# Two heads per turn in the score maxima of the last two query tiles

## The diff under test

For query tiles 2 and 3, two units of one head each make one turn: both score matmuls go into two banks, then both mask matmuls follow. A group's 11 units become 7 turns, of which 4 are pairs. The turns are issued beside seven of the ten score units instead of beside each, four turns (five units) of group 1 are issued ahead of the first score unit instead of six units, and the places of three transposes among group 0's maxima are renumbered.

```diff
+def max_turns(c):
+
+    units = max_units(c)
+    return [units[n:n + 1] for n in range(3)] + [units[n:n + 2] for n in range(3, len(units), 2)]
+
+
+MAX_TURNS_AT = [0, 1, 3, 4, 6, 7, 9]
...
-        def pe_max(pe, c, unit):
-
-            i, r0, n = unit
-            width = (i + 1) * P
-            bank = X.pe_take(pe, (c, unit))
-            heads = bank[:, 0:n * width].rearrange("p (h k) -> p h k", h=n)
-            pe.matmul(heads, qT[:, c, i * P:(i + 1) * P], kz[:, HG * c + r0:HG * c + r0 + n, 0:width],
-                      start=True, stop=False)
-            pe.matmul(heads[:, :, i * P:width], ident16[:, :], mask16[:, :].unsqueeze(1).to_broadcast([P, n, P]),
-                      start=False, stop=True).then_inc(X.filled, 1)
+        def pe_max(pe, c, turn):
+
+            banks = []
+            for i, r0, n in turn:
+                width = (i + 1) * P
+                heads = X.pe_take(pe, (c, (i, r0, n)))[:, 0:n * width].rearrange("p (h k) -> p h k", h=n)
+                pe.matmul(heads, qT[:, c, i * P:(i + 1) * P], kz[:, HG * c + r0:HG * c + r0 + n, 0:width],
+                          start=True, stop=False)
+                banks.append(heads[:, :, i * P:width])
+            for (i, r0, n), out in zip(turn, banks):
+                pe.matmul(out, ident16[:, :], mask16[:, :].unsqueeze(1).to_broadcast([P, n, P]),
+                          start=False, stop=True).then_inc(X.filled, 1)
...
-                later = {2: ("kT", 2), 4: ("qT", 2), 8: ("kT", 3)}
-                for n, unit in enumerate(max_units(0)):
-                    pe_max(pe, 0, unit)
+                later = {1: ("kT", 2), 3: ("qT", 2), 5: ("kT", 3)}
+                for n, turn in enumerate(max_turns(0)):
+                    pe_max(pe, 0, turn)
...
                 next_max(3)
                 pe_mT(pe, 0)
-                next_max(3)
+                next_max(1)
...
-                        next_max(2 if u == NU - 1 else 1)
+                        if u in MAX_TURNS_AT:
+                            next_max(1)
```

More of the change, by code:

```diff
@@ L1214, in _ @@
                 M.wait_read(pe, ("kT again", 0))
-                later = {2: ("kT", 2), 4: ("qT", 2), 8: ("kT", 3)}
-                for n, unit in enumerate(max_units(0)):
-                    pe_max(pe, 0, unit)
+                later = {1: ("kT", 2), 3: ("qT", 2), 5: ("kT", 3)}
+                for n, turn in enumerate(max_turns(0)):
+                    pe_max(pe, 0, turn)
                     if n in later:
                         pe_columns(pe, [later[n]])
-                ahead = iter([(c, unit) for c in range(1, NG) for unit in max_units(c)])
+                ahead = iter([(c, turn) for c in range(1, NG) for turn in max_turns(c)])
                 def next_max(n):
-                    for c, unit in islice(ahead, n):
-                        if unit == max_units(c)[0]:
+                    for c, turn in islice(ahead, n):
+                        if turn == max_turns(c)[0]:
                             M.wait_read(pe, ("qT", c))
-                        pe_max(pe, c, unit)
+                        pe_max(pe, c, turn)
                 next_max(3)
                 pe_mT(pe, 0)
-                next_max(3)
+                next_max(1)
                 for c in range(NG):
```

## The program it belongs to

```python
x = x + 0.5 * ffn(layernorm(x))
x = x + attn(layernorm(x))
x = x + 0.5 * ffn(layernorm(x))
# attn, cut to its core:
scores = einsum('bhqd,bhkd->bhqk', q, k) / sqrt(8)
scores = where(causal, scores, -inf)
ctx = einsum('bhqk,bhkd->bhqd', softmax(scores, axis=-1), v)
y = x + ctx @ wo.T
return y + (silu(rms_norm(y) @ w1.T) * (rms_norm(y) @ w3.T)) @ w2.T
```

## Where the time went without the edit

| what | value |
|---|---|
| three runs, median | 171.37 us |
| the profiled execution's own time | 171.66 us |
| span of the profiled core | 170.1 us (cores 168.3 to 170.1) |
| busy: TensorE, weight loads, VectorE, ScalarE, GpSimd | 140.6, 109.2, 101.0, 99.3, 53.4 us |
| maxima: score matmuls (L772), 44 | 18.6 us, 438 ns each |
| maxima: mask matmuls (L774), 44 | 11.2 us, 254 ns each |
| maxima: reductions (L781), 44 | 26.1 us, 637 ns each |
| exponentials (L821), 40 | 22.7 us, 602 ns each |
| share of L772 and L774 in the chain that ended last | 5% and 1% |

### One profiled run, no edit

The page is one execution under the profiler, slowest core; times in us unless marked ns, Lnnn a source line. Parts: engine busy times, 40 slices in busy tenths (PEclk is TensorE's granted clock), DMA queues, the critical chain, the costliest instruction groups (busy, mean ns, idle before and its releaser), DMA issues.

```text
span 170.1 us, 3443 instructions; the slowest of 8 cores (168.3 to 170.1 us)
## 1 busy us (share of the span) xinstructions
PE 140.6 (83%) x957; PEld 109.2 (64%) x961; DVE 101.0 (59%) x228; ACT 99.3 (58%) x221; POOL 53.4 (31%) x80
## 2 busy tenths in 40 slices
PE   5458599429984878998999999986798979999992
PEld 2158399329974664755735655453577967999991
DVE  1498326999574794996957764013237556745452
ACT  0537769334731457968855758762167406899850
POOL 4423369783042459000411412240223324400000
PEclk9978969956995579999999999999569999999999
DMA  5799400000000000000000000000000000000002
GB/s 114 203 299 291 138 6 0 4 0 0 4 0 2 0 0 6 0 0 0 6 0 0 4 0 0 0 4 2 0 0 6 0 0 0 4 0 6 4 2 66
DMA packets 4533, 4.97 MB, mean 29 GB/s; under 512 B 544, under 2 KB 2848, under 8 KB 4512
## 3 DMA queue, kind: packets, MB, share of 16 engines
q1 hardware_dynamic: 4512, 4.70, 9.6%
HBM read 4.43 MB, written 0.26 MB: 28 GB/s over the span
## 4 chain that ended last, share of the span: by engine, by line
PE 59%; ACT 10%; issue 9%; DVE 9%; DMA 7%; SPq 3%; POOL 1%; DVEq 0%; ACTq 0%; POOLq 0%
PE psum L324 14%; PE psum L263 9%; PE psum L812 7%; DMA place<-in_ffn_w 7%; PE psum L844 6%; PE psum L772 5%; ACT wide L757 4%; PE psum L375 3%; PE psum L652 2%; PE psum L332 2%; PE psum L745 2%; PE psum L360 2%; PE psum L694 2%; SPq L948 1%; PE psum L774 1%
## 5 line engine op out<-in xcount | busy, mean ns | idle before, releaser
L324 PE MATMUL psum<-wide,h 128*128 128x256 f32 x224 | 33.1, 295 | 5.7 <-DVE wide L348 5.7
L324 PEld LDWEIGHTS psum<-wide,h 128*128 128x128 f32 x224 | 31.2, 205 | 5.9 <-issue 5.9
L781 DVE TENSOR_REDUCE neg_max<-psum 128x1 f32<-128x384 f32 (+3 forms) x44 | 26.1, 637 | 8.1 <-PE psum L774 7.9
L821 ACT ACTIVATE place<-psum 128x512 f32<-128x512 f32 x40 | 22.7, 602 | 8.9 <-PE psum L812 8.8
L348 DVE TENSOR_TENSOR wide<-g,wide 128x256 fp32r<-128x256 f32 x32 | 13.9, 441 | 13.1 <-ACT g L342 13.0
L832 POOL TENSOR_SCALAR_AFFINE_SELECT place<-place 128x512 f32<-128x512 f32 x16 | 10.0, 635 | 36.0 <-ACT place L821 36.0
L340 ACT ACTIVATE wide<-psum,scales 128x256 fp32r<-128x256 f32 x32 | 15.7, 491 | 6.0 <-PE psum L332 4.6
L772 PE MATMUL psum<-wide,qT 128*128 128x512 f32 (+1 forms) x44 | 18.6, 438 | 0.6 <-ACT qT L751 0.4
L342 ACT ACTIVATE g<-psum,scales 128x256 f32<-128x256 f32 x32 | 15.6, 488 | 5.3 <-DVE wide L348 5.3
L812 PE MATMUL psum<-qT,wide 128*128 128x384 f32 (+2 forms) x64 | 17.7, 355 | 1.0 <-ACT place L821 0.8
L263 PE MATMUL psum<-xT,w 128*128 128x256 f32 x96 | 15.7, 323 | 2.7 <-ACT g L272 1.4
(11 more groups left out here) (114 smaller groups left out, 238.9 us busy)
## 6 DMA issues: line engine op xcount, KB each, us to landing
place<-in_ffn_h SPq DMA_DIRECT2D x4, 512.0 KB, 9.5
place<-in_ffn_w SPq DMA_DIRECT2D x3, 256.0 KB, 5.6
place<-in_attn_w SPq DMA_DIRECT2D x3, 256.0 KB, 7.8
x<-in_x SPq DMA_DIRECT2D x1, 256.0 KB, 3.4
place<-in_attn_qkvo SPq DMA_DIRECT2D x1, 256.0 KB, 10.5
out_x<-x SPq DMA_DIRECT2D x2, 128.0 KB, 2.1
tables<-in_tables SPq DMA_DIRECT2D x1, 162.0 KB, 5.9
half_s<-in_ffn_s SPq DMA_DIRECT2D x1, 64.0 KB, 11.2
```

Source lines behind the costliest of these rows:

```text
L324: pe.matmul(bank, w[:, HI, k, cols], self.b.H[:, j, src, k, dp], start=(k == 0 and dp == HI), stop=False)
L781: v.tensor_reduce(neg_max[:, c % 2, i, r0:r0 + n], seen, AX_X, ALU.max, negate=True).then_inc(X.read["dve"], 1)
L821: act.activation(PT[:, c % 2, u], psum[:, score_bank(n), :], ACT.Exp, scale=SCALE).then_inc(exps, 1)
```

## Measured

The kernel now needs 1.7% more time.

The changed kernel took 173.86 us (median of four runs, 173.27 to 174.49), the kernel before 171.61 us (170.18 to 172.33) beside it: ratio 1.0166, 95% interval 1.0113 to 1.0219, so 1.9 to 3.8 us slower; whether it is slower by more than 2% stays open. The forecast was 170.8 us with a range of 169.2 to 172.3. Runs that another state of the chip disturbed are left out of all ratios.

What follows compares the result with a forecast made beforehand. TensorE was taken to set the pace where the change acts; gains of 0.5 us (change-overs) and 0.5 us (idle hole) against 0.5 us of losses gave -0.5 us of 171.4, so 170.8 us, range 169.2 to 172.3.

Steps and rivals of the forecast that it cites:

- the size of that wait in group 0: In group 0's maxima, a pair can hold VectorE up by some tenths, partly behind ScalarE's copies.
- In the stretch where the change acts TensorE sets the pace: Second group's turns: TensorE busy all 10.80 us, ScalarE 6.95, VectorE 7.17; in the first group's 8.70 us TensorE 7.75.
- 0.2 twice beside the score units: Pairs following at score units 0 and 1: second matmul waits for a bank VectorE holds, about 0.2 us lost, twice.
- 0.1 for ScalarE: Fewer matmuls beside score units 8 and 9 may expose a wait for ScalarE, another 0.1 us or so.
- The prediction's own way to the other side: Three-bank ring: TensorE and VectorE wait 0.15 us at each of 16 pairs, ending at 172.8; slower by over 2%: 0.03.
- the hole at the first exponentials: TensorE idles 0.84 us for the first exponentials; pairs beside score units 0 and 1 fill it, estimated gain 0.5 us.
- a change-over: Mask matmul to full-width matmul: one per pair instead of two, 0.04 to 0.06 us each, about 0.5 us saved.
- the ten that were counted: About 10 pairs fall into the stretch that TensorE bounds, saving 0.04 to 0.06 us each, about 0.5 us.

Runs made afterwards that it cites:

- the first experiments: Three variants of the changed kernel, run together: old order in the turn (ratio to the kernel before 1.0105), pairs in group 0 alone (1.0106), four banks (1.0161).

## Afterwards

### Why the prediction was wrong

**The main cause.** The attention stage, from the first score matmul of the maxima to the transposes behind the attention, took 51.3 us instead of 49.3, and 1.3 us of that arose in the maxima of group 0, because pairs on three banks make TensorE and VectorE take turns. With pairs, TensorE issues two score matmuls into two banks before either gets its mask, and VectorE can take neither until the masks are in. With three banks in rotation the second score matmul of a pair needs the bank of the first unit of the pair before, which VectorE still reads. So VectorE finishes, TensorE then starts a score matmul and two masks, and VectorE waits for them. In the maxima of group 0, where VectorE's reductions and ScalarE's copies run at nearly full load and no score unit fills the gap, the eleven reductions went from one piece of 6.18 us to 7.45 us in pieces, and the stretch from the first score matmul to the copy of the maxima from 7.1 to 8.4 us. Four runs show that it is this. With pairs in group 0 alone the attention stage was 1.27 us longer than before and the kernel took 172.61 us (ratio 1.0106, 1.0052 to 1.0159). With the turns left in place and only the old order inside them (score, mask, score, mask), the stretch was 7.1 us again. With the pairs kept and a fourth bank it was 7.05 us, in both runs that had one: it was the bank, not the order as such.

The Trainium skill, in PSUM — Partial Sum Buffer, The four PSUM rules, says that a matmul's output lies in one bank of 512 float32 columns; the trace agrees in that none of the 44 score matmuls of the maxima is wider (28 of 512 columns, 16 of 384). In this kernel each has a bank to itself until its reduction of 0.55 to 0.69 us is over.

**The step that failed: the size of that wait in group 0.** The prediction began with "In the stretch where the change acts TensorE sets the pace". That is so beside the score units of groups 1 and 2, but in group 0's maxima VectorE set it: its reductions filled 6.18 of the 7.1 us without a break. The wait that pairs bring there was put down to "some tenths, partly behind ScalarE's copies" and then left out of the sum, whose 0.5 us of losses are 0.2 twice beside the score units and 0.1 for ScalarE. It was 1.3 us, and next to nothing was hidden. A pair's cycle there is 72.61 - 71.13 = 1.48 us, while two reductions need 1.29 us in one go and less in a longer run. ScalarE's copies gave no cover either, since TensorE issues their transposes between the pairs: ScalarE waited 0.62 us for the last of them, and the columns of the maxima, which TensorE started 7.9 us after the first score matmul before (74.64 - 66.72), came after 9.2 us (75.48 - 66.28). The prediction's own way to the other side named the ring of three banks and its mechanism, but at 0.15 us for each of 16 pairs, which gave 172.8 us, beyond the range it stated; it was about 0.3 us (1.3 / 4) for each of the four pairs of group 0, and 0.3 us in all for the eleven beside the score units (below).

**A second step that failed: the hole at the first exponentials.** The prediction counted 0.5 us for maxima moved into the 0.84 us in which TensorE idled for the first exponential. The hole only moved: the first group's score units (the score matmuls with keys on the partitions, whose exponentials ScalarE takes) took 8.78 us instead of 8.86. ScalarE, busy for 7.58 of them with its table load, exponentials and copies, sets the end there: TensorE waits 0.18 us for it ahead of the seventh score unit and 0.45 us ahead of the first one of the next group. That stretch began 0.4 us earlier, since one unit fewer stood ahead of it, and that unit was paid for later, in a stretch that TensorE fills: with the same eleven units beside groups 0 and 1, six instead of five fell beside group 2.

**A step that was too small: the placement.** With the old order inside the turns the stage still took 49.72 us against 49.26. These 0.46 us belong to the turns' places. The prediction allowed 0.1 us for a wait for ScalarE where score units 8 and 9 have fewer matmuls beside them. The trace of the change shows such waits (TensorE waits three times instead of once for an exponential, for the same 0.8 us in all) and a longer start of each matmul behind a wait, but the 0.46 us were not taken apart further.

**Steps that held.** A pair does save a change-over: two heads and the next score unit took 0.89 us in pairs (0.47 + 0.13 + 0.29) and 0.95 us in the old order (0.23 + 0.07 + 0.29 + 0.07 + 0.29), so 0.06 us. But seven pairs, not the ten that were counted, stand beside the score units of groups 1 and 2, which TensorE bounds. Where pairs follow at score units 0 and 1 of these groups, the way from the first pair to the third score unit took 2.03 us against 1.80 in the old order: 0.23 us lost, where the prediction had 0.2, twice. On balance the eleven pairs beside score units lost: from the first score unit to the copy of group 2's context the change took 36.1 us, and 35.8 with the old order in the same places.

By stretches the stage gained and lost 1.27 us (group 0's maxima), -0.37 (to the first score unit), 0.48 (to the copy of group 0's context) and 0.63 (to that of group 2's), together +2.0 us, at the lower end of the measured interval (1.9 to 3.8).

**What stays open.** The median ran 2.25 us higher and the ratio says some 2.8 us. What is above 2.0 arose outside the stage. Averaged over cores and runs the spans went from 168.5 (the runs of the kernel before that ran beside the first experiments) to 170.8 us, +2.3; the rest is the distance from that average to the slowest core, 0.8 us before and 1.6 after. By the same average the kernels of the four other runs lie 0.2 to 0.7 us further above the kernel before than their stages do. In the profiled executions the last part, behind the attention, took 53.2 to 54.2 us on the cores before and 52.8 to 55.0 after, though none of its instructions changed. On the slowest core after, the granted clock (the third number from the row's end) fell twice in it:

```profile
117.60:126.60 9.00, 6.96 (x29) 4.38 (x30) 3.27 (x10) 2.53 (x12) 1.19 (x4) 0.66 0.00 1
126.60:136.60 10.00, 9.18 (x68) 8.38 (x68) 5.83 (x16) 7.07 (x18) 3.60 (x5) 0.96 0.01 2
136.60:146.60 10.00, 9.16 (x63) 7.96 (x63) 5.37 (x19) 2.44 (x7) 2.43 (x5) 0.83 0.00 0
```

The second fall, microsecond by microsecond on that core:

```profile
140.00:141.00 1.00, 0.16 (x3) 0.07 (x2) 0.79 (x3) 0.00 (x0) 0.10 (x1) 0.99 0.00 0
141.00:142.00 1.00, 1.00 (x4) 0.65 (x5) 0.79 (x5) 0.29 (x1) 0.00 (x0) 0.50 0.00 0
```

TensorE idled 0.84 us there for rows that VectorE normalises, and then had half the clock (0.50, the lower of its two levels) until between 144 and 145 us. The slowest core of the profiled execution before idled 0.83 us at the same place and stayed at 1.00:

```profile
139.00:140.00 1.00, 0.57 (x3) 0.46 (x5) 0.90 (x4) 0.12 (x1) 0.00 (x0) 1.00 0.00 0
140.00:141.00 1.00, 0.65 (x3) 0.10 (x1) 0.70 (x4) 0.26 (x1) 0.20 (x2) 1.00 0.00 0
```

On another core after, whose last part took 52.8 us, the clock stayed at 1.00 from 125 to 155 us. Whether the shifted end of the attention stage makes the second fall likelier was not shown.

### What to carry to other kernels

If the producer hands over two units at a time, three buffers are too few for the consumer to go on meanwhile and four are enough: pairs on three banks lose, pairs on four (8.4 us back to 7.05 where the reductions set the pace) do not. That a burst of b units needs 2b buffers follows by the same reasoning, but only single units and pairs were run. Before saving a change-over of 0.06 us on the producer, look at the stretch where the consumer is the busy one; there a longer burst is a later hand-over. And when a rotation changes its length, start the new one with the bank that has been free longest: one wrong start cost a wait of 0.60 us.

### What the runs showed of the hardware that was not expected

Reductions in one run start closer together than one of them lasts: a reduction of 512 columns takes 0.69 us, two in a row 1.29 us and the eleven of group 0 (seven of 512 columns, four of 384) together 6.18 us. Each break costs this overlap beside the idle time: the four breaks of group 0 have 0.14, 0.28, 0.33 and 0.20 us of idle time, and with four overlaps of 0.08 us that is the whole 1.27 us.

A score matmul for which TensorE had to wait adds 0.47 us to the chain, one behind another score matmul 0.23 to 0.24. A wait on TensorE so costs its own length and about 0.2 us more. The Trainium skill, in TensorE: Matmul & The Clock Gate, Step-by-step: what each phase is for, says that a matmul's drain is hidden under the next one in a stream, and that an isolated one pays for it; the trace agrees in kind with these 0.47 and 0.23 us.
